# The mask of a windowed attention enters the score banks as two 64-row matmuls, with one row that serves the first query group

### Which function is being tuned?

```python
sim = jnp.einsum('bhwie,bhwje->bhwij', bq, bk2) * QK_SCALE      # bk2: previous window, own window
mask = (it < jb) | (it > jb + w) | (jb == -1)
sim = jnp.where(mask, -jnp.finfo(sim.dtype).max, sim)
attn = jax.nn.softmax(sim, -1)
out = jnp.einsum('bhwij,bhwje->bhwie', attn, bv2)
```

### What was edited?

The identity and the mask tile are replaced by tiles in two equal halves of 64 partitions. In each half, rows 0 to 31 of the pick matrix say to which of the 32 positions in its window each of the 128 queries belongs, and row 32 says which queries are in the first of the four windows; the rest is zero. The mask tile holds the 32-row mask pattern, and in row 32, for the first step of a batch row only, the large negative value over the 32 keys of the previous window. One bank's mask is now the product of the lower 64 partitions, the other's that of the upper 64. Each matmul still has 128 output rows and 512 columns. The mask constant in DRAM grows from 2 x 64 to 4 x 64 elements a partition.

```diff
-    first = np.where(w[:, None] == 0, MASKED, prev)
-    m = np.stack([np.concatenate([prev, own], 1), np.concatenate([first, own], 1)], 1)
+    row = np.arange(P) % (P // 2)
+    pat = np.where((row < W)[:, None], np.concatenate([prev, own], 1), 0.0)
+    first = np.where((row[:, None] == W) & (np.arange(DH)[None, :] < W), MASKED, pat)
+    pick = np.where((row < W)[:, None], i[None, :] == row[:, None], (row[:, None] == W) & (w[None, :] == 0))
+    m = np.concatenate([np.stack([pat, first], 1), pick.reshape(P, 2, DH)], 1)
...
-        identb = sb("identb", [P, P], BF16)
-        maskf = sb("maskf", [P, 2, DH])
+        pickb = sb("pickb", [P, P], BF16)
+        maskf = sb("maskf", [P, 4, DH])
...
-                    nc.tensor.matmul(bank[3 + h][:, :], identb[:, :],
-                                     maskb[:, 1 if j == 0 else 0, :, :].rearrange("p h k -> p (h k)"),
+                    r = slice(h * DH, (h + 1) * DH)
+                    nc.tensor.matmul(bank[3 + h][:, :], pickb[r, :],
+                                     maskb[r, 1 if j == 0 else 0, :, :].rearrange("p h k -> p (h k)"),
                                      start=True, stop=False, skip_group_check=True)
...
-                    nc.vector.tensor_copy(identb[:, :], ident[:, :])
+                    nc.vector.tensor_copy(pickb[:, :].rearrange("p (v k) -> p v k", v=2), maskf[:, 2:4, :])
                     for h in range(HH):
-                        last = nc.vector.tensor_copy(maskb[:, :, h, :], maskf[:, :, :])
+                        last = nc.vector.tensor_copy(maskb[:, :, h, :], maskf[:, 0:2, :])
```

### Where does the old version spend its time?

How to read it: one execution, slowest core, us unless ns; L and a number is a source line. 1 busy time by engine, 2 the same in 40 slices (tenths; PEclk the granted TensorE clock), 3 DMA queues, 4 the chain that set the end, 5 groups by cost and what they waited for, 6 DMA issues and landing times.

```text
span 3453.9 us, 108159 instructions
## 1 busy us (share of the span) xinstructions
PE 3233.1 (94%) x45916; PEld 2089.8 (61%) x46108; DVE 3171.4 (92%) x2914; ACT 2438.2 (71%) x3945; POOL 2706.3 (78%) x1265
## 2 busy tenths in 40 slices
PE   5657999999999999999999999999999999999996
PEld 3325666666666666666666666666666666666663
DVE  6759999999999999999999999999999999999992
ACT  4645777777777777777777777777777777777764
POOL 4547888888888888888878888888888888888871
PEclk9889999999999999999999999999999999999996
DMA  2001111122111122111122111112211122211111
GB/s 77 2 0 32 40 42 39 40 55 57 38 44 39 39 53 57 41 42 42 38 52 54 47 39 41 42 51 52 50 39 40 42 52 51 49 41 39 41 41 39
DMA packets 150433, 148.32 MB, mean 43 GB/s; under 512 B 39228, under 2 KB 95424, under 8 KB 149952
## 3 DMA queue, kind: packets, MB, share of 16 engines
q1 hardware_dynamic: 149952, 141.39, 16.6%
HBM read 19.62 MB, written 2.10 MB: 6 GB/s over the span
## 4 chain that ended last, share of the span: by engine, by line
PE 38%; DVE 26%; ACT 12%; issue 10%; POOL 5%; SPq 2%; DMA 1%; ACTq 0%; DVEq 0%; POOLq 0%
PE bank L574 11%; PE bank L673 7%; DVE rot L1405 6%; PE mid L583 4%; DVE rot L1411 4%; DVE raw L1397 4%; PE mid L624 4%; PE bank L644 4%; DVE Pr L1369 4%; PE mid L611 4%; ACT sq L911 3%; POOL FX L1164 3%; ACT mid L944 3%; DVE mx L1347 2%; ACT raw L903 2%
## 5 line engine op out<-in xcount | busy, mean ns | idle before, releaser
L574 PE MATMUL bank<-wqkv,xs 128*128 128x512 f32 x2304 | 1133.0, 605 | 11.0 <-ACT raw L903 8.5
L1145 POOL TENSOR_TENSOR rr<-ssm,nhalf 128x32 f32<-128x32 f32 x192 | 1051.8, 5478 | 16.0
L1155 POOL TENSOR_TENSOR swp<-raw,TS 128x1024 f32<-128x1024 f32 x384 | 896.8, 2356 | 175.1 <-DVE raw L1397 175.1
L903 ACT ACTIVATE raw<-bank 128x512 f32<-128x512 f32 x768 | 447.5, 598 | 424.2 <-PE bank L574 258.4
L574 PEld LDWEIGHTS bank<-wqkv,xs 128*128 128x128 f32 x2304 | 394.4, 191 | 310.4 <-issue 267.2
L1397 DVE TENSOR_TENSOR raw<-raw,rr 128x2048 f32<-128x2048 f32 x192 | 489.9, 2552 | 16.8 <-POOL rr L1145 16.8
L1391 DVE TENSOR_REDUCE ss<-sq 128x16 f32<-128x1024 f32 x384 | 463.5, 1207 | 23.7 <-ACT sq L911 12.1
L583 PE MATMUL mid<-ident,rot 128*128 128x128 f32 x3072 | 416.6, 279 | 52.0 <-DVE rot L1411 23.1
L583 PEld LDWEIGHTS mid<-ident,rot 128*128 128x128 f32 x3072 | 336.9, 142 | 204.1 <-ACT OT L950 134.6
L1411 DVE TENSOR_TENSOR rot<-rot,swp 128x2048 f32<-128x2048 f32 x192 | 440.1, 2292 | 21.1 <-DVE rot L1405 1.4
L1405 DVE TENSOR_TENSOR rot<-raw,TC 128x2048 f32<-128x2048 f32 x192 | 434.1, 2261 | 0.0
(11 more groups left out here) (134 smaller groups left out, 4443.8 us busy)
## 6 DMA issues: line engine op xcount, KB each, us to landing
PT<-PTd SPq DMA_DIRECT2D x1344, 64.0 KB
xs<-F SPq DMA_DIRECT2D x192, 64.0 KB, 1.9
wqkv<-d_wqkv SPq DMA_DIRECT2D x36, 256.0 KB, 3.3
VT<-V SPq DMA_DIRECT2D x144, 64.0 KB
BT<-PTd SPq DMA_DIRECT2D x288, 32.0 KB
fwo<-d_fwo SPq DMA_DIRECT2D x6, 512.0 KB, 4.1
d_out<-X SPq DMA_DIRECT2D x8, 256.0 KB, 2.3
w<-d_w SPq DMA_DIRECT2D x6, 341.0 KB
```

Source lines behind the costliest of these rows:

```text
L574: nc.tensor.matmul(bank[bk][:, :], xs[:, j, :], wqkv[:, c, :], start=True, stop=True)\
L903: nc.scalar.activation(raw[:, j % 2, c * 512:(c + 1) * 512], bank[RAW_BANK[c]][:, :], ACT.Copy)\
L1145: pool.tensor_tensor(rr[:, :], ssm[:, :], nhalf[:, :], ALU.pow).then_inc(rr_ready, 1)
L1155: last = pool.tensor_tensor(dst[:, :, :, t, :], src[:, :, :, 1 - t, :], tab.unsqueeze(2).broadcast_to([P, 2, HEADS, 32]), ALU.mult)
```

### How fast was the old version?

| what | value |
|---|---|
| median of 3 runs | 3457.04 us (3456.49 to 3458.78) |
| profiled execution, its own time | 3455.64 us |
| its span | 3453.9 us |
| PE (TensorE matmul) busy | 3233.1 us, 94% |
| PEld (TensorE weight load) busy | 2089.8 us, 61% |
| DVE (VectorE) busy | 3171.4 us, 92% |
| ACT (ScalarE) busy | 2438.2 us, 71% |
| POOL (GpSimd) busy | 2706.3 us, 78% |
| mean granted TensorE clock, of full speed | 0.978 |

### What happened to the run time?

About level: a run takes 0.16% less time than it did.

| | before | changed |
|---|---|---|
| median | 3456.55 us (3453.47 to 3461.72, 20 runs) | 3451.42 us (3447.96 to 3455.52, 20 runs) |
| ratio to before, 95% interval | | 0.9984, [0.9978, 0.9990] |
| profiled execution's span | 3453.9 us | 3449.2 us |

The kernel gained 5.1 us; the interval allows 3.5 to 7.6. The forecast was 3446, a gain of 11. The time lies in the forecast range, but a change of 0.16% is the outcome "within 0.2%", which had a chance of 0.31, and not the one over 0.2%, which had 0.60. The mean granted clock was 0.978 over the runs of the changed kernel, and 0.978 over 26 runs of the kernel before, so the clock is not what changed.

What follows compares the result with a forecast made beforehand. TensorE and VectorE are both nearly full, neither bounding alone; 88 path steps at 0.12 to 0.22 us give 11 to 19 us, counted as about 11 after VectorE takes over in part: 3446 us, range 3431 to 3458.

Steps and rivals of the forecast that it cites:

- That the two 64-row products overlap: Mask products on TensorE: on different rows and banks they were expected to overlap; if not, nothing changes.
- What a step saves on the lead: Mask pair ahead of the scores: 0.22 us saved, or 0.12 if the second's 0.10 us weight load comes first.
- That the rest of a step stays as it is: Scores after the mask: never stated; the prediction used 1.57 us a step and listed no change to it.
- The share on the path: Scores hold 4% of the chain, some 138 us, so 88 of 192 steps; mask pair assumed on the path there too.
- That VectorE takes over a part: VectorE, idle only 18 us in 500, takes over in part of these steps, leaving about 11 of 11 to 19 us.
- The way to a slower time: Earlier TensorE work shifts VectorE and GpSimd into more contention, 0.1 us on each step's path: about 3476 us; slower 0.09.

### Why the prediction had the direction right and twice the gain

The cause of the 5.1 us: the two mask products now run side by side, and the first score pass of a step starts 109 ns earlier, counted from the last matmul pass ahead of the mask (this time is called the lead below: 967 ns before, 858 after). A part is lost again because the 128 score passes spread over a longer time, 1461 ns from the first start to the last instead of 1415. In the trace before, the score passes stand on the chain of waits that ended last, the path that sets the end, in 80 of the 192 steps. In these 80 the lead falls by 109 ns and the scores grow by 34, and 80 times 75 ns is 6.0 us, beside 5.1 measured with an interval of 3.5 to 7.6.

**That the two 64-row products overlap** was right. Their start times lie 3 or 4 ns apart in 191 of 192 steps, and the pair takes 0.39 us in the trace, as one did (0.38). With both products put on the same 64 partitions, and nothing else changed, the second started 226 ns after the first, the pair took 0.60 us and the kernel 8.1 us more than before, not 5.1 less. The prediction had said that without overlap nothing changes; that was wrong, as the change of tile shape told of next costs about 0.1 us all the same. The Trainium skill, on the page "TensorEngine Tiling (Array Packing)", section "Key Properties", says that different tiles can load weights and multiply in parallel; the trace agrees, with both loads and both products starting within 4 ns.

**What a step saves on the lead**, forecast as 0.12 to 0.22 us with the lower end if a weight load has to come first, came out at 0.11, just under the lower end. The reason given was not the right one; the 0.10 us of a load and the gap that really opens happen to be alike, so the nearness is in part luck. The second load does not wait for the first product. Both loads wait together: the last 128-row pass streams for 0.43 us, and they start 0.525 us after its start. The scores then start 0.32 us behind products that stream for about 0.22 (the 226 ns above). About 0.1 us stands open at each place where the tile shape changes, and the change made two such places of one (128 rows to 64 x 128, and that to 64 x 32). With the mask written by eight products on tiles of 64 x 32, as the scores have them, the second gap went and the scores started 0.23 us behind the mask. The same section of that Trainium skill page says that a change of the tiling mode drains TensorE; the traces agree, with about 0.1 us each time.

**That the rest of a step stays as it is** was the step that failed; the prediction never named it. The score passes are the same 128 in number and 226 ns each, but cover 322.2 us of the span instead of 313.2. The slowdown goes with the lead and not with the form of the mask: with both products on the same 64 partitions the lead is 1074 ns and the scores take 1382, in the kernel before it is 967 and they take 1415, with the change 858 and 1461, and with the 128-row products of before cut to half of their columns (which leaves half of the heads without a mask) 754 and 1456. The first 33 score passes start within 268 ns in all four of these kernels; all of the difference comes later. It lies in a few single gaps: from the 34th pass on, gaps of more than 40 ns between neighbouring starts add up to 78, 94, 134 and 133 ns a step, in the same order. What makes these gaps was not shown. The Trainium skill, on the page "TensorE: Matmul & The Clock Gate", section "Architectural detail: the array is 16× 32×32, not 1× 128×128", gives TensorE a queue 64 deep. 32 passes and their 32 weight loads are 64 instructions, so a queue that is full at the start and then refilled too slowly is one conjecture for why the loss begins where it does. No run here varied the refill.

**The share on the path**, forecast as 88 of 192 steps by the scores' rounded 4% of the chain, was about right: unrounded it is 3.6%, 124 us, and the passes stand on the chain in 80 steps. Taking these numbers in turn, 88 steps at 0.12 us are the 11 us of the forecast, 80 steps at 109 ns would be 8.7, and the scores' 34 ns bring that to 6.0. With both products on the same 64 partitions the same 80 steps lose 86 ns each, lead and scores together. That is 6.9 us, beside 8.1 measured with an interval of 4.8 to 11.1.

**That VectorE takes over a part** was true in kind but small at this size. TensorE's wait for the rotated q and k, which VectorE writes, rose from 1.1 to 4.2 us between 500 and 3300 us, and the score passes stand on the chain in 78 steps instead of 80. The same wait is larger where more is taken: with the lead cut by 0.21 us, by the half-width products or by the eight tiles, this wait was 15.4 and 19.6 us, and the gains were 9.1 and 3.8 us, where 80 steps at the 193 and 163 ns saved there would give 15 and 13. How much of that difference the waits make up, and why the two gains differ, stays open.

**The way to a slower time**, more contention between VectorE and GpSimd, did not come: VectorE was busy 3171.4 us before and 3171.8 after, GpSimd 2706.3 and 2706.4.

### What carries over to other kernels?

Two matmuls that use different halves of the rows, and write to different banks, did run side by side here; but price the change of tile shape with them, here 0.1 us for each new one. Small products on the tile shape of what comes next avoid one such change. Here that cut the lead by 0.1 us more, though the kernel's time did not follow (0.9990 of the time before, beside 0.9984). A saving ahead of a long run of short matmuls is not the saving at its end: compare the start and the last pass of that run too. Where two engines are nearly full, multiply a saving by the number of steps in which the engine is on the path, and expect less for each further step.

### What was not expected of the hardware?

Between 1074 and 858 ns from the last pass ahead of the mask to the first score pass, the same 128 score passes took 1382, 1415 and 1461 ns: of 216 ns won ahead of them they gave 79 back. At 760 ns (the mask on eight tiles) and 754 ns (half of the mask's columns) the scores took 1437 and 1456, so the effect did not go on growing.
